# Layer 2's end in one stage: expert rows gathered and normalised beside the feed-forward, the gate worked tile by tile inside

### What is the reference?

```python
xn = _layernorm(x, axis=-1)
s = _L2_attn_ref(xn, ...)
g = _silu(_L2_ffn_ref(xn, ...))
x = x + s * g
```

```python
# end of the sequence branch
h = layernorm(x, ln3_g, ln3_b)
return x + jax.nn.silu(h @ w1) * (h @ w3) @ w2
# end of the expert branch
outputs = jnp.zeros((N, d_), x.dtype).at[top_idx.reshape(-1)].add(weighted.reshape(-1, d_))
final = _layernorm(outputs.reshape(b_, s_, d_), ln_g, ln_b)
```

### What was edited?

The change takes `collect`, its normalisation and the store of the gate out of the place after the experts; layer 2's scan follows the experts at once, and `slots` is kept until the layer's end. There, one joint stage holds everything that was spread over the feed-forward's stage and the first stage of layer 3:

- `load_all`: the three groups of layer 3's weights, issued together on GpSimd's queue and waited for once;
- `gather_rows_of`: GpSimd clears `tok` in 16 pieces and issues the 64 indirect transfers, with one semaphore for each tile;
- the same `layernorm` "ln2c"; the feed-forward waits for its last tile by semaphore instead of a barrier;
- a new `gated_mlp`, written out without a hardware loop. For each tile of rows VectorE sums and centres them token-major, ScalarE squares, VectorE sums the squares; in two halves ScalarE takes the root and VectorE the reciprocal; VectorE scales, TensorE turns the rows between its matmuls, and ScalarE applies gain, shift and Silu out of PSUM. GpSimd multiplies with the finished tile of the sequence branch and adds the layer's input, which SyncE's queue fetches; SyncE stores each tile back to `x_d`. The table `turn_at` says after which tile of the feed-forward which tiles of rows are turned;
- `ternary`, now rounding in place, behind the rest on VectorE.

Layer 3's weights therefore have their places before the attention starts (`last_weights`), its convolution weights are multiplied in place, and in its scan the tile `hc` lies in the free part of the output buffer. Layer 3 starts with the stage of its normalisation.

The diff, cut to its core:

```diff
+def load_all(nc, name, pairs, inside):
+
+    with phase(nc, name, inside) as (block, loaded):
+        @block.gpsimd
+        def _(pool):
+            for dst, src in pairs:
+                pool.dma_start(dst, src).then_inc(loaded, 16)
+            pool.wait_ge(loaded, 16 * len(pairs))
+    return loaded, 16 * len(pairs)
...
-        hc = sb("hc", [P, RING, SG, TILE])
+        hc = out[:, 6 * TILE:(6 + RING * SG) * TILE].rearrange("p (n s t) -> p n s t", n=RING, s=SG) if l3 \
+            else sb("hc", [P, RING, SG, TILE])
...
+def gated_mlp(nc, w, h, s, tok, fetched, x_old, x, inside, after):
 
     M = 4
-    K = U * M
+    K = NT * M
+    lag = 2
+    HALF = NT // 2
+    turn_at = {n: (n - HALF // 2,) for n in range(HALF // 2, HALF)}
+    turn_at.update({8: (4, 5), 9: (6, 7), 10: (8,), 11: (9, 10)})
+    turn_at.update({n: (n - 1,) for n in range(12, NT + 1)})
...
+        back = ctx.enter_context(nc.psum_tensor("gm_back", [P, 2, 4, P], F32))
+        sl, hg = sb("s", [P, 4, TILE]), sb("hg", [P, 4, TILE])
+        sq, g, xo = sb("sq", [P, 2, 4, P]), sb("g", [P, 2, TILE]), sb("xo", [P, 4, TILE])
...
+        @block.sync
+        def _(sp):
+
+            def fetch(t):
+                sp.dma_start(xo[:, t % 4], x_old[:, tile(t)]).then_inc(xo_in[t % 4], 16)
+
+            sp.wait_ge(*after)
+            for t in range(4):
+                fetch(t)
+            for t in range(NT):
+                sp.wait_ge(final, t + 1)
+                sp.dma_start(x_old[:, tile(t)], x[:, tile(t)]).then_inc(stored, 16)
+                if t + 4 < NT:
+                    fetch(t + 4)
+            sp.wait_ge(stored, NT * 16)
...
+            def turn_back(t):
+                pe.wait_ge(scaled, t + 1)
+                if t >= 2:
+                    pe.wait_ge(g_ready, t - 1)
+                for b in range(4):
+                    mm = nc.tensor.transpose(back[:, t % 2, b], tok[:, t * 4 + b], w["eye"])
+                mm.then_inc(turned, 1)
+
+            pe.wait_ge(*after)
+            for n in range(K + lag):
+                if n < K:
+                    if n >= 2:
+                        pe.wait_ge(gated, n - 1)
+                    for a, name in enumerate(("gm_w1", "gm_w3")):
+                        mm = nc.tensor.matmul(up[:, n % 2, a], w[name][:, (n % M) * P:(n % M + 1) * P],
+                                              h[:, tile(n // M)], start=True, stop=True)
+                    mm.then_inc(up_ready, 1)
+                m = n - lag
+                if m >= 0:
+                    t = m // M
+                    pe.wait_ge(gated, m + 1)
+                    if m % M == 0 and t >= 2:
+                        pe.wait_ge(done, t - 1)
+                    nc.tensor.matmul(down[:, t % 2], w2[:, m % M], hg[:, m % 4],
+                                     start=m % M == 0, stop=m % M == M - 1).then_inc(down_ready, 1)
+                    if m % M == M - 1:
+                        for j in turn_at.get(t, ()):
+                            turn_back(j)
+            turn_back(NT - 1)
...
+            def square(t):
+                act.wait_ge(centred, t + 1)
+                if t >= 2:
+                    act.wait_ge(var_ready, t - 1)
+                nc.scalar.activation(sq[:, t % 2], four(tok, t), ACT.Square).then_inc(squared, 1)
+
+            def root(half):
+                act.wait_ge(var_ready, (half + 1) * HALF)
+                at = slice(half * NBLK // 2, (half + 1) * NBLK // 2)
+                nc.scalar.activation(std[:, at], var[:, at], ACT.Sqrt, scale=1.0 / P, bias=w["eps_col"]).then_inc(std_ready, 1)
+
+            def silu_g(t):
+                act.wait_ge(turned, t + 1)
+                if t >= 2:
+                    act.wait_ge(final, t - 1)
+                nc.scalar.activation(g[:, t % 2], back[:, t % 2].rearrange("p b c -> p (b c)"), ACT.Silu,
+                                     scale=w["moe_g"], bias=w["moe_b"]).then_inc(g_ready, 1)
+
+            for n in range(K):
+                act.wait_ge(up_ready, n + 1)
+                if n >= 4:
+                    act.wait_ge(gated, n - 3)
+                nc.scalar.activation(sl[:, n % 4], up[:, n % 2, 0], ACT.Silu).then_inc(silu_ready, 1)
+                t, r = n // M, n % M
+                if t < HALF and r in (1, 2):
+                    square(2 * t + r - 1)
+                if r == 0 and t in (HALF // 2, HALF):
+                    root(t // (HALF // 2) - 1)
+                if r == 2:
+                    for j in turn_at.get(t - 1, ()):
+                        silu_g(j)
+            for t in (NT - 1, NT):
+                for j in turn_at[t]:
+                    silu_g(j)
...
+            G = nc.gpsimd
+            for t in range(NT):
+                pool.wait_ge(g_ready, t + 1)
+                pool.wait_ge(done, t + 1)
+                G.tensor_tensor(g[:, t % 2], g[:, t % 2], s[:, tile(t)], ALU.mult).then_inc(weighed, 1)
+                pool.wait_ge(weighed, t + 1)
+                pool.wait_ge(xo_in[t % 4], t // 4 * 16 + 16)
+                G.tensor_tensor(x[:, tile(t)], xo[:, t % 4], g[:, t % 2], ALU.add).then_inc(final, 1)
...
+            def centre(t):
+                dve.wait_ge(fetched[t], 64)
+                V.tensor_reduce(four(total, t), four(tok, t), AX, ALU.add).then_inc(totalled, 1)
+                dve.wait_ge(totalled, t + 1)
+                V.scalar_tensor_tensor(out=four(tok, t), in0=four(total, t).unsqueeze(2).broadcast_to([P, 4, P]), scalar=-1.0 / P,
+                                       in1=four(tok, t), op0=ALU.mult, op1=ALU.add).then_inc(centred, 1)
+
+            def variance(t):
+                dve.wait_ge(squared, t + 1)
+                V.tensor_reduce(four(var, t), sq[:, t % 2], AX, ALU.add).then_inc(var_ready, 1)
+
+            def inverse(half):
+                at = slice(half * NBLK // 2, (half + 1) * NBLK // 2)
+                dve.wait_ge(std_ready, half + 1)
+                V.reciprocal(rstd[:, at], std[:, at]).then_inc(rstd_ready, 1)
+
+            def scale(t):
+                dve.wait_ge(rstd_ready, t // HALF + 1)
+                V.tensor_tensor(four(tok, t), four(tok, t), four(rstd, t).unsqueeze(2).broadcast_to([P, 4, P]),
+                                ALU.mult).then_inc(scaled, 1)
+
+            def add_s(t):
+                dve.wait_ge(down_ready, (t + 1) * M)
+                V.tensor_tensor(s[:, tile(t)], down[:, t % 2], s[:, tile(t)], ALU.add).then_inc(done, 1)
+
+            for n in range(K):
+                dve.wait_ge(silu_ready, n + 1)
+                if n >= 4:
+                    dve.wait_ge(down_ready, n - 3)
+                V.tensor_tensor(hg[:, n % 4], sl[:, n % 4], up[:, n % 2, 1], ALU.mult).then_inc(gated, 1)
+                t, r = n // M, n % M
+                if r == 1 and t in (HALF // 2, HALF):
+                    inverse(t // (HALF // 2) - 1)
+                if r < 2 and t < HALF:
+                    centre(2 * t + r)
+                if r == 2 and t:
+                    add_s(t - 1)
+                if r >= 2 and t < HALF:
+                    variance(2 * t + r - 2)
+                if r == 3:
+                    for j in turn_at.get(t, ()):
+                        scale(j)
+            add_s(NT - 1)
+            scale(NT - 1)
...
-def collect(nc, w, y_slots, slots, tok, y):
...
+def gather_rows_of(nc, slots, y_slots, tok, inside):
+
+    names = " ".join(f"fetched{n}" for n in range(NBLK // 4))
+    with phase(nc, "zeroed " + names, inside) as (block, zeroed, *fetched):
         last_slot = y_slots.shape[0] - 1
 
         @block.gpsimd
         def _(pool):
-            pool.wait_ge(zeroed, 1)
+            for t in range(NBLK // 4):
+                nc.gpsimd.memset(tok[:, t * 4:t * 4 + 4].rearrange("p b c -> p (b c)"), 0.0).then_inc(zeroed, 1)
             for b in range(NBLK):
...
+    return fetched
...
-def gate_with(nc, tag, x_old, s, g_old, x, x_out=None, inside=None):
...
-            collect(nc, we, y_slots, slots, tok, spare)
-            layernorm(nc, "ln2m", spare, spare, we, we["moe_g"], we["moe_b"])
-            load(nc, "g_kept", [(g_d, spare)])
         mamba(nc, w, parts, False, r0, xn, xn, bc_d)
     h = r0[:, 0:N]
...
+    w3, parts3, loads3 = last_weights(nc, last, groups, w0)
...
-        layernorm(nc, "ln2c", xn, h, w, w["ln3_g"], w["ln3_b"])
-        gated_mlp(nc, w, h, xn)
-    return lambda stage: gate_with(nc, "gw2", x_d, xn, g_d, x, x_d, stage)
-
-
+        with joint(nc) as stage:
+            with nc.sbuf_tensor("l2_rows", [P, NBLK, P], F32) as tok:
+                w3["loaded"] = load_all(nc, "last_loaded", loads3, stage)
+                fetched = gather_rows_of(nc, slots, y_slots, tok, stage)
+                normed = layernorm(nc, "ln2c", xn, h, w, w["ln3_g"], w["ln3_b"], inside=stage)
+                gated_mlp(nc, w, h, xn, tok, fetched, x_d, x, stage, normed)
+                ternary(nc, "t3", w3, (w3["w_upT"], w3["w_downT"]), stage)
+    return w3, parts3
...
```

(48 more changed lines are left out.)

166 lines of the change are left out of this document (35 added, 131 removed).

### Where does the old version spend its time?

One profiled execution on the slowest core, in us unless ns is written; L12 is line 12 of the kernel. 1 busy time (PEld: TensorE's weight loads), 2 busy tenths in 40 slices (PEclk: granted clock), 3 DMA queues, 4 the chain that ended last, 5 costly groups with the idle time before them and its releaser, 6 DMA issues. The chain is left out here.

```text
span 5230.9 us, 47582 instructions
## 1 busy us (share of the span) xinstructions
PE 3863.2 (74%) x13249; PEld 1764.4 (34%) x13312; DVE 3682.8 (70%) x5327; ACT 2542.3 (49%) x3906; POOL 2823.1 (54%) x2140
## 2 busy tenths in 40 slices
PE   4444456999649837888887778998949777777776
PEld 1111122764225612333332344554413222222222
DVE  5999865125547636999999644545343599999998
ACT  3444331334438715666665334445236555555554
POOL 2666456017254447999998210110001488888887
PEclk7777677999879968999999989998979899999998
DMA  1010111212211114444443232330030244444442
GB/s 48 35 37 15 69 44 42 68 54 81 92 56 57 43 32 166 154 154 156 153 157 131 70 64 39 46 44 6 0 110 17 99 136 134 134 138 134 141 134 101
DMA packets 161983, 443.11 MB, mean 85 GB/s; under 512 B 28182, under 2 KB 51416, under 8 KB 160080
## 3 DMA queue, kind: packets, MB, share of 16 engines
q1 hardware_dynamic: 142512, 381.91, 23.8%
q0 software_dynamic: 19232, 58.46, 3.2%
HBM read 367.87 MB, written 72.88 MB: 84 GB/s over the span
## 5 line engine op out<-in xcount | busy, mean ns | idle before, releaser
L1591 ACT ACTIVATE mb_h<-m_dt,m_a_neg 128x512 f32<-128x512 f32 x1024 | 664.9, 681 | 723.3 <-DVE m_hc L1744 548.4
L1455 PE MATMUL mb_y<-m_hc,m_diag_y 128*128 128x512 f32 x1024 | 544.3, 666 | 272.0 <-POOL m_hc L1671 156.0
L1735 DVE TENSOR_TENSOR_SCAN mb_h<-mb_h,m_u 128x1024 f32<-128x1024 f32 x320 | 734.0, 2294 | 10.8 <-DVE mb_h L1724 0.5
L1692 POOL TENSOR_TENSOR m_u<-m_bsb,m_dtx 128x1024 f32<-128x1024 f32 x256 | 596.1, 2357 | 21.3 <-DVE mb_h L1735 14.6
L1455 PE MATMUL mb_y<-m_hc,w_common 128*128 128x512 f32 x1024 | 497.0, 625 | 144.7 <-DVE m_hc L1744 84.7
L1692 POOL TENSOR_TENSOR m_u<-m_bsb,m_xs 128x1024 f32<-128x1024 f32 x256 | 598.4, 2358 | 0.0
L1671 POOL TENSOR_TENSOR m_hc<-m_hs,m_csb 128x1024 f32<-128x1024 f32 x192 | 452.0, 2354 | 155.4 <-DVE m_hs L1735 153.7
L1735 DVE TENSOR_TENSOR_SCAN m_hs<-mb_h,m_u 128x1024 f32<-128x1024 f32 x192 | 437.5, 2279 | 0.2 <-POOL m_u L1692 0.2
L1455 PEld LDWEIGHTS mb_y<-m_hc,m_diag_y 128*128 128x128 f32 x1024 | 194.7, 206 | 616.3 <-POOL m_hc L1671 224.3
L2208 DVE TENSOR_REDUCE at_mx<-at_ps_s 128x4 f32<-128x512 f32 (+1 forms) x256 | 242.7, 957 | 217.1 <-PE at_ps_s L2022 217.0
L1744 DVE TENSOR_TENSOR m_hc<-mb_h,m_csb 128x1024 f32<-128x1024 f32 x320 | 391.7, 1224 | 5.4 <-issue 1.1
(11 more groups left out here) (496 smaller groups left out, 8285.2 us busy)
## 6 DMA issues: line engine op xcount, KB each, us to landing
m_bsb<-bc_rows SPq DMA_DIRECT2D x256, 512.0 KB, 4.9
m_csb<-bc_rows SPq DMA_DIRECT2D x256, 512.0 KB, 4.0
at_q<-q_parts SPq DMA_DIRECT2D x144, 128.0 KB
x_slots<-d_zeros SPq DMA_DIRECT2D x8, 1024.0 KB, 5.0
kept_x<-r SPq DMA_DIRECT2D x2, 4096.0 KB, 13.3
xg_xg<-x_slots SPq DMA_DIRECT2D x32, 256.0 KB, 2.7
y_slots<-xg_yo POOLq DMA_DIRECT2D x32, 256.0 KB, 2.3
xl_xg<-x_slots SPq DMA_DIRECT2D x32, 256.0 KB, 2.7
```

The costliest lines, as they stand in the source:

```text
L1455: mm = nc.tensor.matmul(ps_y[:, h], weight, hc[:, q % RING, s], start=False, stop=g == GROUPS - 1 and s == SG - 1)
L1591: ins = nc.scalar.activation(ps_h[:, q % 2, s], dt[:, i % 2, h], ACT.Exp, scale=a_neg[:, n:n + 1])
L1692: nc.gpsimd.tensor_tensor(u[:, q % RING], bsb[:, n % RING], dtx[:, i % 2, h].unsqueeze(1).broadcast_to([P, SG, TILE]), ALU.mult).then_inc( ...
L1735: V.tensor_tensor_scan(flat(to), flat(ps_h[:, q % 2]), flat(u[:, q % RING]), 0.0, ALU.mult, ALU.add).then_inc(h_ready, 1)
```

### What were the times without the change?

| | us |
|---|---|
| median of three timed runs | 5246.19 |
| lowest and highest of them | 5244.78, 5263.1 |
| the profiled execution's own time | 5232.52 |
| its span, first to last instruction | 5230.9 |
| busy in the span: PE / DVE / ACT / POOL | 3863.2 / 3682.8 / 2542.3 / 2823.1 |
| TensorE's mean granted clock | 0.886 |

### What happened to the run time?

Faster: a run takes 3.6% less time than it did.

The kernel after takes 5064.55 us (median of four runs, 5060.25 to 5070.04); before takes 5250.95 beside it (5244.78 to 5263.1). The ratio is 0.9643 [0.9621, 0.9664]: 186.4 us less, where the prediction's sum said 187.5, and inside the range of 5034 to 5086. Timed twice more against before, the ratio was 0.9666 [0.9645, 0.9686] and 0.9648 [0.9623, 0.9674].

What follows compares the result with a forecast made beforehand. Stages run one behind another, with gathers, normalisation and transfers exposed and TensorE bounding the feed-forward. Savings of 146.8 and 40.7 us sum to 187.5, giving 5045 or 5058.7 by base; forecast 5052, range 5034 to 5086.

Steps and rivals of the forecast that it cites:

- Removed after the experts: Between experts and layer 2's scan: collecting, its normalisation and the 4 MB store leave the path, saving 146.8 us, at most 148.8.
- Normalisation beside the gather: Layer 2's normalisation before the feed-forward, with gathers on GpSimd's queue: 38.86 us, as in layer 1, against 37.05 alone.
- The loop: Layer 2's feed-forward: TensorE's own 167.85 us plus 7.2 for 16 sets of four transposes at 0.45.
- Squares, roots, centring at nothing: ScalarE's and VectorE's added work in the feed-forward loop stays hidden; exposed roots would cost 5 us, table exchanges up to 41.
- The gather at nothing: GpSimd's 64 gathers, 1.333 us each, land 7 to 11 us before VectorE needs them, so no cost.
- The end: From TensorE's end in layer 2 to layer 3: 12.1 us, of which GpSimd's gating tail 6.4 and store with exit 5.73.
- The moved buffer: In layer 3's scan the tile for products with C changes buffer; no instruction changes shape, so no price.
- the two bases: Starting times for the whole kernel's saving: profiled execution 5232.52 us, giving 5045, and median of timed runs 5246.19, giving 5058.7.
- rival 2: In layer 2's feed-forward each gather waits for a VectorE operation, so rows come 44 us later: 5089 us; chance 0.04.
- rival 3: Gathers beside VectorE's denser work in layer 2 slow to 4.8 us or more, undoing the gain; 5273 at 5 us; chance 0.02.

Runs made afterwards that it cites:

- short_tail: Kernel after with the last row tiles turned earlier, rounding inside the loop and the last tile gated on VectorE; ratio 0.9630 of before.
- gathers_twice: Kernel after with each of the 64 gathers of expert rows issued twice, the second into an unused tile; layer 2's end 297.1 us, 71.5 more.

### Why was the prediction right, point by point?

- *Removed after the experts*: 146.8 predicted, 148.6 measured. The border of the collecting's own start was the less apt one; the distance behind another store, the upper bound (148.8), was nearly exact.
- *Normalisation beside the gather*: 38.86 predicted, 38.1 measured.
- *The loop*: 175.05 predicted, 173.84 measured; the transposes were priced 0.45 for four and cost 0.31 to 0.43, and the sum counted all 16 sets where the last two stand behind the loop's end.
- *Squares, roots, centring at nothing*: right; loads only at the roots and the Silu behind them, and VectorE could be filled to 20.73 of 21 us without cost.
- *The gather at nothing*: right, with 15.9 us of cover in place of 7 to 11. The pace was right; the first gather went out 15.7 us behind the stage's start and not "at the latest" 22.7, as the three loads were issued together and waited for once.
- *The end*: 12.1 predicted, 13.6 measured. The price of GpSimd's operations was mis-sized (1.45 and 1.59 for 1.265 where VectorE works beside it). The way out of the stage took 6.6 from GpSimd's end in place of 5.73, and by another mechanism: the prediction laid a store and its landing there, but the store had landed 4.6 us before layer 3 began, and GpSimd's drain, longer the more gathers the stage had issued, ended last. That the two came out within 0.9 us of each other is luck. The lower bound of 3.35, layer 1's exit "without a store", ended by the same drain.
- *The moved buffer*: nothing, as said.
- *What it had not*: a cost of the places that layer 3's weights take ahead of the attention. The sentence "Nothing in the trace ties a duration to a place" stands for layer 3's buffer, but some 10 us of the attention very likely hang on places. That the total came out so near, 186.4 for 187.5, is partly luck: this loss was hidden by terms that erred the other way, as the rest of the kernel saved 194.5. And the base: the profiled execution had a clock in the attention that no other trace reached; the value between the two bases, 5052, was 12.6 us low, inside the range. From the median of before alone the sum gave 5058.7.
- *Two slips in the text*: rival 2's price, 5089, lies outside the range that is said to hold most of it, and rival 3's 5273 is reckoned from the profiled time where the other rivals are reckoned from 5052. Neither rival came about.

### What carries over to other kernels?

Here work that waits on transfers cost its whole length at either place where it stood alone, and moving it gained nothing by itself; laid beside a stage that one other engine fills, it cost only what it added to that engine and to the stage's exit. Price such a move by the engine that bounds the stage, and by the slack of the value that it waits for: here two steps of lead let VectorE be filled to the brim. At a stage's end, look at which engine reaches the barrier last, in the sequencer's rows too: here it was GpSimd, which looked done, and an earlier end of its work (`short_tail`) brought layer 3 forward. Compare two traces stage by stage, and take a second trace of the same kernel before explaining a stage that the change does not touch.

### What was not expected of the hardware?

- The attention takes 726 to 751 us in before and variants with its tile places, by the clock that it is granted (0.93 to 0.89 in its loop), while the rest of the kernel stays within 0.12% (4504 to 4509).
- Some 10 us of it very likely hang on where its tiles lie, by three timed comparisons and the traces; the mechanism is open.
- The drain that ends GpSimd's part of a stage costs more the more indirect gathers the stage has issued, even when they landed long before: it ended 5.56 us after GpSimd's last operation behind 64 gathers (`after`, and the same in `short_tail`), and 9.23 behind 128 (`gathers_twice`). Layer 3 followed 1.0 to 1.1 us after it each time, while the last store, landed 4.6 us before layer 3 in `after` and 1.9 in `short_tail`, did not set the exit. What the drain does is not shown; no run issues fewer gathers.
